# Taking the reciprocals of the attention denominators in two column halves, one per step

## The chip, the cores and the metric

One core of one Trainium2 chip runs the whole program. The metric is the device time of one execution in microseconds (us); less is better. Engines carry the names of the profile: PE is TensorE (matmuls), DVE is VectorE, ACT is ScalarE, POOL is GpSimd, SP is SyncE, which issues most of the DMAs.

## What is computed

The input `x` holds 8 images of 256 channels by 64 x 64 pixels. Cut to what matters here, the reference does this:

```
x = x + conv_ref(ln_c(x))          # mixer: layer norm over channels, then linear attention
t = to_tokens(x)
t = t + ffn_ref(ln_t(t))           # 8 experts, each token goes to one, capacity 1.25
x = from_tokens(t)

# inside conv_ref
qkv = conv1x1(x); agg = conv1x1_grouped(conv5x5_depthwise(qkv))
q, k, v = relu(q), relu(k), concat(v, ones)
vk  = einsum('bgdn,bgen->bgde', v, k)
out = einsum('bgde,bgen->bgdn', vk, q)
out = out[:, :, :8] / (out[:, :, 8:] + 1e-15)     # the denominators
out = batchnorm(conv1x1(out))
```

The change is about the division: each group of 8 channels has its own denominator at each pixel.

## The kernel before, in words

The program has three parts: mixer and dispatch (`mixer_and_dispatch`), the experts (`experts`, 71 blocks of 512 tokens) and the way back to channels by pixels (`finish`). The change lies in the first part, which takes the 8 images one after the other: the first 7 in a hardware loop (`more` is True: the next image's layer norm runs along), the last by itself (`more` is False).

For each image, q, k, v and their convolved forms are made in six chunks of channels; then comes the attention stage, which the function `image` (L106) writes out for all engines at once. It is called once per engine with a table `ph` of that engine's own functions, so the order of the calls in `image` is the order of the instructions in each engine's queue; a phase in which an engine has no part is `nothing`. The stage goes over s = 0 to 10 in steps. There are NT = 8 tiles of 512 pixels, and each step works on several tiles at different depths:

- `den` (L769 on PE, L946 on ACT): for each two tiles r, PE computes the 16 + 16 denominators of both tiles for all four channel quarters into one PSUM bank of 128 x 512, and ACT copies them, with 1e-15 added, to `den[r % 2]`, two buffers in the SBUF tensor `kt`. `den(0)` comes before the loop; `den(s // 2 + 1)` is called at the start of each even step.
- `recip` (L1141 on DVE): the reciprocal of `den`, in place (L1143); then `rec[r % 2]`, as a rounded part (a cast, L1144) and the rest (a subtraction, L1145). The last one adds to the semaphore `rec_done`. It is called in the even steps, after `mu`, one pair ahead of its use. `link` puts a wait for the instruction's own end behind it.
- `attend` (L782 on PE, L1147 on DVE): PE spreads the reciprocals of tile s to all channels by 2 x 4 matmuls (L787) into four banks `G`, after `rec_done` for pair s // 2; DVE multiplies each with q (L1150) into `ao[s % 2]`. There are three `G` banks, so PE's fourth pair of matmuls needs the bank that DVE's first product has emptied.
- `inverse`, `mu`, `norm`, `square`, `var` (only with `more`): the layer norm of the next image's tiles. PE averages (L639, L647, L655), ACT squares and takes the root (L893, L900), DVE subtracts, inverts and scales (L1069, L1074, L1078), POOL adds the two channel halves ahead of it (L555).
- `proj` (L790 on PE, L983 on ACT): the projection of tile s - 1, in four row blocks (L797 to L800). ACT evicts them to `y1` (L988); between the evictions stand the square, the root for the tile before (`root2`, L972) and the normalised rows (L979). After the fourth it makes `xb` for the next tile (`with_bias`, L965), which PE's next `proj` waits for. Two `T` banks alternate over the four row blocks and `var`.
- `moments`, `logit` (L1154, L1170 on DVE): mean and variance of tile s - 2 (L1159, L1163) and its gate logits.
- `count` on PE (L804, last matmul L814) and `rank` on DVE (L1189, first L1194): the place of each token of tile s - 3 in its expert's list. From there GpSimd scatters the rows (L588).

`count` and `rank` come last in a step, so DVE's first product of step s + 1 stands behind the rank, which waits for PE's count of step s.

Of the kernel before, what the change touches and what calls it, by code (L numbers as in the profile page):

```python
# [9 lines left out]
NT = NTOK // TILE  # L10
# [95 lines left out]
def image(ph, more):  # L106

    ph["tr"](0)
    ph["prep"](0)
    for t in range(NCHUNK):  # L110
        if t + 1 == NCHUNK:
            ph["fold"](0)
        ph["conv"](t, 0)
        if t + 1 == NCHUNK:
            ph["fold"](1)
        if t + 1 < NCHUNK and t + 1 != FIRST_Q:
            ph["qkv"](t + 1)
        ph["conv"](t, 1)
        if CHUNKS[t][0] == "k":
            ph["tr"](t + 1)  # L120
            ph["flush"](t)
        if CHUNKS[t][0] == "v":
            ph["flush"](t)
            if t + 1 == FIRST_Q:
                ph["qkv"](t + 1)
            ph["vka"](CHUNKS[t][1])
            if t + 1 == FIRST_Q:
                ph["prep"](t + 1)
            else:
                ph["tr"](t + 1)  # L130
    ph["out"]()
    ph["den"](0)
    ph["recip"](0)
    for s in range(NT + 3):
        if s % 2 == 0 and s + 2 < NT:
            ph["den"](s // 2 + 1)
        if s < NT:
            ph["attend"](s)
        if more and 1 <= s <= NT:
            ph["inverse"](s - 1)  # L140
        if more and s < NT:
            ph["mu"](s)
        if s % 2 == 0 and s + 2 < NT:
            ph["recip"](s // 2 + 1)
        if more and 1 <= s <= NT:
            ph["norm"](s - 1)
        if more and s == 0:
            ph["square"](s)
        if 1 <= s <= NT:
            ph["proj"](s - 1)  # L150
        if more and s < NT:
            ph["var"](s)
        if more and s > NT:
            for w in ((0, 1), (2, 3, 4, 5))[s - NT - 1]:
                ph["window"](0, w)
        if 2 <= s < NT + 2:
            ph["moments"](s - 2)
            ph["logit"](s - 2)
        if s >= 3:
            ph["count"](s - 3)  # L160
            ph["rank"](s - 3)
    if more:
        for w in (6, 7):
            ph["window"](0, w)


def psum_rings():

    def banks(more):
        main, turn = [], []  # L170
        ph = dict(inverse=nothing, square=nothing, recip=nothing, prep=nothing, out=nothing, vka=nothing, den=nothing,
                  moments=nothing, logit=nothing, count=nothing, rank=nothing,
                  mu=lambda u: main.append(("mu", u)), norm=lambda u: main.append(("norm", u)),
                  var=lambda u: turn.append(("var", u)),
                  window=lambda t, w: main.append(("qkv", t, w)),
                  qkv=lambda t: main.extend(("qkv", t, w) for w in range(NT)),
                  tr=lambda t: turn.extend(("tr", t, m) for m in range(NTR)),
                  conv=lambda t, half: turn.extend(("ct", t, p - 1) for p in range(4 * half, 4 * half + 4)
                                                   if p and CHUNKS[t][0] != "q"),
                  flush=lambda t: turn.append(("ct", t, 7)),  # L180
                  attend=lambda s: main.extend(("inv", s, c) for c in range(4)),
                  fold=lambda step: turn.extend(("fold", c) for c in range(4 * step)),
                  proj=lambda s: turn.extend(("proj", s, j) for j in range(4)))
        if more is None:
            lead_in(ph)
        else:
            image(ph, more)
        return main, turn

    lead, body, last = banks(None), banks(True), banks(False)  # L190
    return Ring(3, lead[0], body[0], last[0]), Ring(2, lead[1], body[1], last[1])


def mixer_and_dispatch(nc, keep, D):
# [8 lines left out]
    with ExitStack() as ctx:  # L203
# [8 lines left out]
        def sem(name):  # L212
            return ctx.enter_context(nc.semaphore(name))
# [57 lines left out]
        den = [kt[:, i * 512:(i + 1) * 512] for i in range(2)]  # L271
# [26 lines left out]
        den_full, den_out = sem("den_full"), sem("den_out")  # L298
# [303 lines left out]
        def _(pe):  # L602
# [69 lines left out]
            def one_image(b, more):  # L672
# [131 lines left out]
                def count(s):  # L804
# [4 lines left out]
                    for j in range(3):  # L809
# [5 lines left out]

                ln = norms(b)
                image(dict(ln, norm=nothing, qkv=qkv, tr=tr, prep=nothing, conv=conv, flush=lambda t_: turn_conv(t_, 7), vka=vka, fold=fold, out=out,
                           den=dens, recip=nothing, attend=attend, proj=proj, moments=nothing, logit=nothing, count=count,
                           rank=nothing), more)
# [55 lines left out]
        def _(act):  # L875
# [37 lines left out]
            def one_image(b, more):  # L913
# [84 lines left out]
                def moments(s):  # L998
                    if s + 1 == NT:
                        root2(s)  # L1000
                        rows(s)

                ln = norms(b)
                image(dict(ln, qkv=qkv, tr=tr, prep=prep, out=lambda: with_bias(0), vka=nothing, fold=fold, den=dens,
                           attend=nothing, proj=proj, moments=moments, logit=nothing, recip=nothing, count=nothing, rank=nothing,
                           flush=lambda t_: turned(act, b, t_, 7, 0, copy),
# [8 lines left out]
        def _(dve):  # L1015
            V = nc.vector
# [75 lines left out]
            def one_image(b, more):  # L1092
                here = [0]

                def link(ins):

                    here[0] += 1
                    ins.then_inc(chain, 1)
                    dve.wait_ge(chain, b * LINKS + here[0])
# [38 lines left out]
                        kv(CHUNKS[t_][1])  # L1138
                        V.memset(vta[:, :, :, 128:129], 1.0)

                def recip(r):  # L1141
                    dve.wait_ge(den_out, b * (NT // 2) + r + 1)
                    link(V.reciprocal(den[r % 2], den[r % 2]))  # L1143
                    link(V.tensor_copy(rec[r % 2][:, 0, :], den[r % 2]))  # L1144
                    V.tensor_tensor(rec[r % 2][:, 1, :], den[r % 2], rec[r % 2][:, 0, :], ALU.subtract).then_inc(rec_done, 1)  # L1145

# [42 lines left out]
                def rank(s):  # L1189
# [16 lines left out]

                ln = norms(b)
                image(dict(ln, qkv=qkv, tr=tr, prep=prep, out=nothing, vka=lambda h: kv(2 + h), fold=nothing, den=nothing, recip=recip,
                           attend=attend, proj=nothing, moments=moments, logit=logit, count=nothing, rank=rank,
                           flush=lambda t_: turned(dve, b, t_, 7, 1, copy),  # L1210
# [555 lines left out]
```

## Time and profile before

| | |
|---|---|
| median of 3 runs | 6154.21 us (6145.57 to 6160.24) |
| profiled execution | 6153.06 us, its span 6151.2 us |
| mean granted TensorE clock | 0.947 |
| busy, share of the span | PE 88%, DVE 57%, ACT 46%, POOL 39% |
| mixer, dispatch | 8 images, about 4160 us of the span |
| experts, way back | the remaining 1990 us |

The span runs from the first to the last instruction of the program. A busy share is taken over the whole span and says nothing of a single stage. In the rows below, times are in us from the start of the span, and what stands in brackets is the time that the engine stood idle before the instruction, with the instruction that ended it.

### The profile page before, as it was taken

Reading aid. Unit: us, or ns where it says so; the run is one execution under the profiler, and the core shown is the slowest. Engines: PE = TensorE matmul, PEld = TensorE weight load, DVE = VectorE, ACT = ScalarE, POOL = GpSimd, SP = SyncE. Lnnn points to the kernel's source line nnn. Section 1 sums busy time; section 2 is a strip of 40 time slices with the busy share of each in tenths; the row PEclk is TensorE's granted clock in tenths of the full one; section 3 lists DMA queues with packets and bytes.
Section 4 is the critical chain, followed back from the end, with each engine's and each line's share of the span. In section 5 each row is a group of like instructions: output and inputs, shape, how many; then the busy total and the mean of one; then the engine's idle time right before and its main releaser. Section 6 shows DMA issues by size and latency. Waiting matters only on the chain. (4 is left out here: it accounts for less than half of the span.)

```text
span 6151.2 us, 99062 instructions
## 1 busy us (share of the span) xinstructions
PE 5412.0 (88%) x33380; PEld 4492.1 (73%) x33380; DVE 3536.8 (57%) x5687; ACT 2853.0 (46%) x4642; POOL 2421.7 (39%) x1947
## 2 busy tenths in 40 slices
PE   6978898898998989889899798887999999999975
PEld 4766676776676777667667677766888888888864
DVE  4546556555655755655565565555666666666642
ACT  2333343433433434343344343435667666666742
POOL 2332432432333243243243323413655555556540
PEclk8999999999999999999899999998999999999986
DMA  5863324324323333332332432323444444444329
GB/s 162 244 188 102 122 92 129 119 77 140 130 96 127 104 108 114 121 113 95 125 126 82 134 109 87 129 86 134 156 148 150 159 156 151 152 157 134 114 90 399
DMA packets 481569, 824.33 MB, mean 134 GB/s; under 512 B 53181, under 2 KB 342022, under 8 KB 479104
## 3 DMA queue, kind: packets, MB, share of 16 engines
q1 hardware_dynamic: 424064, 698.98, 34.9%
q0 software_dynamic: 39680, 86.67, 4.3%
q10 hardware_dynamic: 17408, 33.56, 1.4%
q8 instruction: 208, 3.41, 0.2%
q14 instruction: 209, 1.71, 0.1%
HBM read 510.92 MB, written 331.11 MB: 137 GB/s over the span
## 5 line engine op out<-in xcount | busy, mean ns | idle before, releaser
L566 POOL TENSOR_TENSOR toep<-dwt,pwt 128x512 f32<-128x512 f32 x512 | 681.6, 1338 | 954.8 <-PE V L721 925.6
L1425 PE MATMUL H<-rowt,w 128*128 128x512 f32 x3408 | 842.1, 404 | 66.5 <-ACT hid L1494 58.1
L1425 PEld LDWEIGHTS H<-rowt,w 128*128 128x128 f32 x3408 | 647.2, 193 | 238.6 <-ACT hid L1494 79.1
L1437 PE MATMUL Y<-w,hid 128*128 128x256 f32 x6816 | 820.0, 280 | 0.0
L1437 PEld LDWEIGHTS Y<-w,hid 128*128 128x128 f32 x6816 | 807.5, 188 | 0.1
L721 PE MATMUL V<-conv_hi_a,toep_hi_a 128*128 128x256 f32 x2048 | 625.3, 305 | 130.6 <-issue 77.7
L666 PE MATMUL G<-xn,wq 128*128 128x512 f32 x1536 | 677.8, 598 | 13.2 <-ACT xn L908 11.8
L721 PE MATMUL V<-conv_in,toep_hi_a 128*128 128x256 f32 x2048 | 598.8, 292 | 0.0
L666 PEld LDWEIGHTS G<-xn,wq 128*128 128x128 f32 x1536 | 288.5, 191 | 356.4 <-issue 338.9
L721 PEld LDWEIGHTS V<-conv_hi_a,toep_hi_a 128*128 128x128 f32 x2048 | 399.2, 195 | 162.4 <-issue 154.1
L1384 POOL TENSOR_TENSOR res<-res,val 128x1024 f32<-128x1024 f32 x71 | 301.9, 4252 | 383.0 <-DVE val L1530 381.5
L1557 DVE TENSOR_TENSOR hid<-act_out,hid 128x512 fp32r<-128x512 f32 x568 | 371.3, 689 | 138.7 <-ACT hid L1494 138.5
L1493 ACT ACTIVATE act_out<-H,b 128x512 f32<-128x512 f32 x568 | 406.3, 715 | 62.9 <-PE H L1425 43.9
L1387 POOL DMA_INDIRECT y<-res,pick x284 | 374.5, 1319 | 135.9 <-issue 72.5
L1395 POOL DMA_INDIRECT res<-y,pick x284 | 324.3, 1142 | 242.9 <-DMA y<-res,pick 176.2
L1494 ACT ACTIVATE hid<-H,b 128x512 fp32r<-128x512 f32 x568 | 408.2, 719 | 0.0
L721 PEld LDWEIGHTS V<-conv_in,toep_hi_a 128*128 128x128 f32 x2048 | 399.7, 195 | 5.7 <-issue 5.7
L721 PE MATMUL V<-conv_hi_b,toep_hi_b 128*128 128x256 f32 x1024 | 320.6, 313 | 93.3 <-DVE conv_in L1122 32.5
L721 PE MATMUL V<-conv_hi_a,toep_lo 128*128 128x256 f32 x1344 | 394.5, 294 | 0.0
L1521 DVE TENSOR_TENSOR w<-w2s,w 128x2048 fp32r<-128x2048 f32 x71 | 176.3, 2483 | 340.5 <-ACT w L1467 340.5
L566 POOL TENSOR_TENSOR q<-dwt,pwt 128x512 f32<-128x512 f32 x176 | 227.4, 1296 | 349.4 <-PE V L721 348.9
L1085 DVE COPY grid<-G 128x512 f32<-128x512 f32 x192 | 133.0, 693 | 398.3 <-PE G L666 398.3
(206 smaller groups left out, 11627.9 us busy)
## 6 DMA issues: line engine op xcount, KB each, us to landing
spill<-grid SPq DMA_DIRECT2D x192, 578.0 KB, 2.8
conv_in<-spill SPq DMA_DIRECT2D x384, 289.0 KB, 4.8
w1s<-in_w SPq DMA_DIRECT2D x71, 1024.0 KB
w2s<-in_w SPq DMA_DIRECT2D x71, 1024.0 KB, 5.9
xt<-in_x SPq DMA_DIRECT2D x128, 512.0 KB, 3.8
slots<-q SPq DMA_DIRECT2D x81, 536.0 KB, 10.4
rows<-slots SPq DMA_DIRECT2D x71, 536.0 KB, 3.6
q_rows<-qe SPq DMA_DIRECT2D x128, 256.0 KB, 2.3
```

Source lines behind the costliest of these rows:

```text
L566: nc.gpsimd.tensor_tensor(matrices(n // 2)[0][:, n % 2, :, :].rearrange("p q (c s) -> p q c s", c=8), dwt[:, t_ % 2, g, :].rearrange("p (q ...
L666: last = mm(o[:, :], wq[:, k, t_, :], xn[:, k, w * TILE:(w + 1) * TILE], start=k == 0, stop=k == 1)
L721: last = mm(o[:, at:at + 256], w[:, n % 2, q, :], v[:, g, y:y + NB, x:x + NB], start=q + hw + hx == 0, stop=q + hw == 4)
L1384: nc.gpsimd.tensor_tensor(res[par][:, :, :], res[par][:, :, :], val[par][:, :, :], ALU.add).then_inc(added, 1)
L1387: nc.gpsimd.indirect_dma_start(out=D["y1"], out_offset=bass.IndirectOffsetOnAxis(ap=pick[(four + 2) % 4][:, j:j + 1], axis=0), in_=res[par ...
L1395: nc.gpsimd.indirect_dma_start(out=res[par][:, j, :], out_offset=None, in_=D["y1"], in_offset=bass.IndirectOffsetOnAxis(ap=pick[four][:, j ...
L1425: last = mm(Hb[f % 4][:, :], w1[par][hw][:, k, 128 * f:128 * f + 128], rowt[par][hx][:, k, :], start=k + hw + hx == 0, stop=k + hw == 2)
L1437: last = mm(Yb[i][:, 256 * (j % 2):256 * (j % 2) + 256], hid[par][hh][:, f, 128 * j:128 * j + 128], w2[par][hw][:, f, :], start=f + hh + h ...
L1493: A(act_out[:, f % 4, :], Hb[f % 4][:, :], ACT.Relu, bias=b1[par][:, f:f + 1])
L1494: A(hid[par][0][:, f, :], Hb[f % 4][:, :], ACT.Relu, bias=b1[par][:, f:f + 1]).then_inc(h_out[f % 4], 1)
L1521: V.tensor_tensor(w[1][:, :, :], src[:, :, :], w[0][:, :, :], ALU.subtract).then_inc((w1_lo, w2_lo)[layer], 1)
L1557: V.tensor_tensor(hid[par][1][:, f, :], act_out[:, f % 4, :], hid[par][0][:, f, :], ALU.subtract)\
```

## The change

The reciprocal of each `den` buffer is taken in two halves of 256 columns. The first half stays where the reciprocal was, in the even step, with the wait for the denominators. The second half, the cast and the subtraction go to the odd step that follows, at the same place (after `mu`, ahead of `norm`). Before the loop both halves of the first pair run in a row. The first half has no `link`.

```diff
     ph["den"](0)
-    ph["recip"](0)
+    for half in range(2):
+        ph["recip"](0, half)
     for s in range(NT + 3):
...
-        if s % 2 == 0 and s + 2 < NT:
-            ph["recip"](s // 2 + 1)
+        if s // 2 * 2 + 2 < NT:
+            ph["recip"](s // 2 + 1, s % 2)
         if more and 1 <= s <= NT:
             ph["norm"](s - 1)
...
-                def recip(r):
-                    dve.wait_ge(den_out, b * (NT // 2) + r + 1)
-                    link(V.reciprocal(den[r % 2], den[r % 2]))
+                def recip(r, half):
+                    part = den[r % 2][:, 256 * half:256 * half + 256]
+                    if half == 0:
+                        dve.wait_ge(den_out, b * (NT // 2) + r + 1)
+                        V.reciprocal(part, part)
+                        return
+                    link(V.reciprocal(part, part))
                     link(V.tensor_copy(rec[r % 2][:, 0, :], den[r % 2]))
                     V.tensor_tensor(rec[r % 2][:, 1, :], den[r % 2], rec[r % 2][:, 0, :], ALU.subtract).then_inc(rec_done, 1)
```

## Rows read from the trace of the kernel before

**Rows 1.** The page: busy time and share of the span by engine.

```profile
PE 5412.0 (88%) x33380; PEld 4492.1 (73%) x33380; DVE 3536.8 (57%) x5687; ACT 2853.0 (46%) x4642; POOL 2421.7 (39%) x1947
```

**Rows 2.** Windows, image 2, steps 1, 4, 5: us; PE, PEld, DVE, ACT, POOL; clock.

```profile
997.40:1014.50 17.10, 17.10 (x105) 12.66 (x105) 6.77 (x12) 5.08 (x10) 2.47 (x2) 0.91 0.18 59
...
1048.20:1064.85 16.65, 16.36 (x102) 13.12 (x100) 15.48 (x40) 5.63 (x13) 5.26 (x5) 1.00 0.29 96
1064.85:1081.08 16.23, 15.50 (x98) 12.75 (x98) 12.06 (x38) 9.38 (x19) 5.67 (x7) 1.00 0.51 157
```

**Rows 3.** DVE's timeline, second image, first products of steps 4 to 7.

```profile
1048.18 0.69 DVE L1150 TENSOR_TENSOR late<-q,G 128x512 f32<-128x512 f32 x1 [1.04 <-PE G L787]
...
1064.85 0.68 DVE L1150 TENSOR_TENSOR kt<-q,G 128x512 f32<-128x512 f32 x1
...
1070.75 1.22 DVE L1078 TENSOR_TENSOR xn<-xn,G 128x1024 f32<-128x1024 f32 x1 [0.57 <-PE G L655]
...
1079.69 0.19 DVE L1194 TENSOR_TENSOR small<-K,carry 128x32 f32<-128x32 f32 x1 [2.50 <-PE K L814]
...
1081.08 0.68 DVE L1150 TENSOR_TENSOR late<-q,G 128x512 f32<-128x512 f32 x1
...
1097.31 0.68 DVE L1150 TENSOR_TENSOR kt<-q,G 128x512 f32<-128x512 f32 x1
```

**Rows 4.** PE's timeline, second image: its waits in steps 3, 5 and 6.

```profile
1030.62 0.72 PE L787 MATMUL G<-rec_b,zeros_and_ones 128*128 128x512 f32 x2 [0.52 <-DVE kt L1150]
...
1033.08 2.05 PE L797 MATMUL T<-att_w,late 128*128 128x264 f32 x8 [0.67 <-ACT xb L965]
...
1065.58 0.74 PE L787 MATMUL G<-rec_a,zeros_and_ones 128*128 128x512 f32 x2 [0.90 <-DVE kt L1150]
...
1081.81 0.73 PE L787 MATMUL G<-rec_b,zeros_and_ones 128*128 128x512 f32 x2 [0.65 <-DVE late L1150]
```

**Rows 5.** ACT's timeline, second image, end of step 2 and start of step 3.

```profile
1027.23 0.30 ACT L972 ACTIVATE stat<-stat,eps 128x4 f32<-128x4 f32 x1 [3.97 <-DVE stat L1163]
...
1030.33 2.69 ACT L965 ACTIVATE xb<-xt,bias 128x256 f32<-128x256 f32 x4
```

**Rows 6.** DVE, groups of instructions: busy, mean ns, idle before; last L1029's own view.

```profile
L1143 DVE RECIPROCAL kt<-kt 128x512 f32<-128x512 f32 x32 | 107.1, 3346 | 119.7 <-ACT kt L950 119.7
...
L1145 DVE TENSOR_TENSOR rec_a<-kt,rec_a 128x512 fp32r<-128x512 f32 x16 | 11.1, 693 | 0.6
...
L1144 DVE CAST rec_a<-kt 128x512 fp32r<-128x512 f32 x16 | 6.8, 427 | 0.5
...
L1029 DVE RECIPROCAL bnr<-bnr x1: 1753/1753/1753, 19.3 to 19.3; 128x256 f32<-128x256 f32 x1
```

**Rows 7.** Timelines around step 1: PE in images 1, 4, 8; DVE in 2, 8.

```profile
493.51 0.73 PE L787 MATMUL G<-rec_a,zeros_and_ones 128*128 128x512 f32 x2 [1.30 <-DVE kt L1150]
...
1014.49 0.69 DVE L1150 TENSOR_TENSOR late<-q,G 128x512 f32<-128x512 f32 x1 [9.11 <-PE G L787]
...
2014.17 0.74 PE L787 MATMUL G<-rec_a,zeros_and_ones 128*128 128x512 f32 x2 [0.33 <-DVE kt L1150]
...
4036.14 3.35 DVE L1143 RECIPROCAL kt<-kt 128x512 f32<-128x512 f32 x1
...
4040.59 0.68 DVE L1150 TENSOR_TENSOR kt<-q,G 128x512 f32<-128x512 f32 x1
...
4041.32 0.96 PE L787 MATMUL G<-rec_a,zeros_and_ones 128*128 128x512 f32 x2 [4.31 <-DVE kt L1150]
```

**Rows 8.** Timelines of DVE and PE, second image, the first pair of tiles.

```profile
981.21 3.35 DVE L1143 RECIPROCAL kt<-kt 128x512 f32<-128x512 f32 x1 [15.03 <-ACT kt L950]
...
985.80 3.78 PE L787 MATMUL G<-rec_a,zeros_and_ones 128*128 128x512 f32 x8 [4.51 <-DVE rec_a L1145]
```

**Rows 9.** Timelines of POOL and DVE, second image, step 3: an addition beside a logit.

```profile
1040.45 1.28 POOL L555 TENSOR_TENSOR dwt<-xt 128x512 f32<-128x512 f32 x1 [14.90 <-DMA xt<-in_x]
...
1040.64 1.14 DVE L1178 TENSOR_TENSOR small<-small,gate_b 128x32 f32<-128x32 f32 x1
```

## The prediction, made before the change was run

> **What bounds the kernel now.** I read the page first: TensorE is busy for most of the span and VectorE for 57% of it [rows 1], so TensorE's order of work sets the time unless somebody makes it wait. The change touches only the attention stage of each image, so I cut that stage of the second image by step (a step runs from one first `ao` product on VectorE to the next). There the two engines change places: in step 4, which holds a reciprocal, VectorE is busy for 15.48 of 16.65 us; in step 5, which holds none, for 12.06 of 16.23 us [rows 2]. The table of windows therefore asks: does TensorE wait for VectorE in the steps around a reciprocal, and not in others?
>
> The periods on VectorE give a first answer. From first product to first product, step 4 takes 1064.85 - 1048.18 = 16.67 us, step 5 takes 16.23 and step 6, also without a reciprocal, 16.23 [rows 3]. So a reciprocal of 3.35 us, with a cast and a subtraction behind it, lengthens step 4 by only 0.44 us. Most of it lies in time in which VectorE would have waited anyway: in step 5 it stands idle 0.57 us ahead of the normalisation and 2.50 us ahead of the ranking, until TensorE's count arrives [rows 3]. At the end of each step the engines hand over to each other: count on TensorE, rank and the first product on VectorE, then the fourth product's matmul on TensorE, which needs the bank that the first product frees.
>
> TensorE's own waits, read next, say what is to be had [rows 4]. Ahead of that fourth matmul it waits 0.90 us after step 4, but 0.65 us after step 5, which had no reciprocal: 0.65 is the handover's floor. After step 2 it waits 0.52 us; no ranking is due there, so that wait has no floor. In step 3 it waits 0.67 us more for `xb`, from ScalarE. ScalarE is late because it sat idle 3.97 us in step 2 until VectorE's moments came; the copy `xb` stands behind that root in its queue and ends at 1030.33 + 2.69 = 1033.02, just ahead of the matmul at 1033.08 [rows 4, 5]. This pattern is the same in the first seven images.
>
> **The change part by part.** Durations: a reciprocal of 512 columns takes 3.346 us, one of 256 columns 1.753, the cast 0.427, the subtraction 0.693 [rows 6]. The even step loses 3.346 + 0.427 + 0.693 = 4.47 us and gets 1.75 back: -2.71. The odd step gets 1.753 + 0.427 + 0.693 = +2.87. So the load is not made the same: 15.48 becomes about 12.8 and 12.06 about 14.9. The heavy step is now the odd one. Two short reciprocals cost 3.506, that is 0.16 us more than the long one. The row of 256 columns is a single instruction on another tile. From below, the new ones could cost exactly half of 3.346 each; from above, no less than 3.346 each if the time did not go by columns. I take 1.753, the same operation at the same width, and keep the ends.
>
> The Trainium skill ("VectorE: DVE Perf Modes", the section on the TRN2 errata) holds that each operation reading SBUF pays a fixed extra latency, and advises tiles of 512 elements or more, which speaks against halving. By it alone, charging 0.16 us for all 32 pairs to the path, the sum below would be 3.8 us later; the trace agrees that a short one costs more than half, and no more than that.
>
> Term one, the seven images with a following one. Step 3: the waits of 0.52 and 0.67 go, since VectorE's moments in step 2 come 2.7 us earlier. `xb` then hangs on TensorE's last projection, not on the root: by the same 2.69 us copy it ends about 2.2 us earlier, ahead of a matmul that moves 1.19 us forward. So -1.19. Step 4: its period falls to that of steps 5 and 6: -0.44. Together -1.63, and times seven -11.4 us.
>
> Term two, step 1. Its products now come after half a reciprocal instead of a whole one with cast and subtraction. TensorE waited for the first of them 1.30 us in the first image and 0.33 in the fourth [rows 7]; elsewhere the view shows no wait: -1.6 us.
>
> Term three, the last image. It has no normalisation to fill the gap, and TensorE waits 4.31 us for the first product of step 1, which starts at 4040.59, right behind a reciprocal that began at 4036.14 [rows 7]. With 1.75 us in front it starts near 4037.9: -2.7 us.
>
> Term four, the first pair of tiles. Nothing covers that reciprocal: TensorE stands idle 4.51 us until it, the cast and the subtraction are done [rows 8]. Both halves run there one after the other: 8 x 0.16 = +1.3 us.
>
> What the odd steps take on costs nothing if these covers hold. Step 1: VectorE waits 9.11 us for TensorE at its end [rows 7]. Step 5: 0.57 + 2.50 = 3.07 us idle against 2.87, the tightest place, 0.2 us to spare [rows 3]; if that cover is gone, each microsecond shows seven times. Step 3: the same order, and TensorE also computes a pair of denominators at its end, over which the ranking runs. Queued behind the moved work on VectorE stand the normalisation, the moments, the logits and the rank; ScalarE's root, its third eviction and TensorE's variance wait for the moments. In step 5 these come about 2.87 - 0.57 = 2.3 us later, which the same root took in step 2 without more than the waits above. The reciprocals' consumer, the attend matmul of the next even step, waits one semaphore as before; it used to have almost a step in hand and now has half. The wait for ScalarE's denominators stays with the first half, in the same place. No DMA is moved, and neither SP's nor GpSimd's queue is passed.
>
> Sum: -11.4 - 1.6 - 2.7 + 1.3 = -14.4 us. The profiled execution took 6153.06 us, 1.2 below the median of the three runs, 6154.21; 6153.06 - 14.4 = 6138.7, so **6139 us**.
>
> **Rivals.** *The odd step becomes the bound.* While GpSimd adds the halves of the next tile for 1.28 us, a VectorE instruction that ran beside it took 1.14 [rows 9], where others of its size and kind take about 0.19 [rows 3]: 0.95 lost. The cast and the subtraction now run in odd steps, nearer to such an addition. If one loses 0.95 us beyond today's losses in steps 3 and 5, step 5 has only 0.2 to spare and step 3 about as much: 0.75 x 2 x 7 = 10.5 us back, 6139 + 10 = 6149. For it: 0.2 us is little. Against: today's losses already lie in these steps, and the addition follows the product of the mean by a transfer, so it should fall behind the subtraction. Chance 0.20. The Trainium skill ("SBUF — State Buffer", the section on the two separate sides) describes such a stall: a port pair shared by VectorE and GpSimd, locked for a whole instruction. The two rows agree: the stretched instruction ends with the addition.
>
> *A reciprocal's time does not go by its columns* (slower). Place: the first pair, on the path eight times, and step 5. With a half of h us, the first pair costs 8 x (2h - 3.35); step 5's 0.2 us is used up near h = 1.95, and from there steps 3 and 5 cost 14 x (h - 1.95). Against terms one to three, 15.7 us, it decides from about h = 2.3: 8 x 1.25 + 14 x 0.35 = 14.9. At h = 3.35 it is 26.8 + 19.6 - 15.7 = +31, or 6184. The 256-column row speaks against; it is one instruction. Chance 0.05.
>
> *The gain is absorbed*: a transfer later in the image is due at its old time, or the stage's end waits for something else; 6154. Against: the next image's windows, transfers and matrices all start from this stage's end. Chance 0.07.
>
> *More is gained.* In step 1 to 2 TensorE's granted clock averages 0.91 over 17.10 us [rows 2], after a stage start full of waits. If fewer waits bring the full level back earlier, up to 0.09 x 17.10 = 1.5 us an image can be had; at half of that, -6: 6133. Chance 0.16.
>
> **How the numbers follow.** My forecast gets 0.52. About 0.2% (12.3 us, 6141.9 and below) is what a measurement of this kernel can tell from no change. The forecast lies only 3 us beyond it, so I give 0.08 of its 0.52 to "within". Faster: 0.44 + 0.16 = 0.60. Same: 0.08 + 0.20 + 0.07 = 0.35. Slower: 0.05. The range runs from 6127, the rival with more gained at its full 12 us, to 6151, past the bounded odd step by 2 us; it leaves out the absorbed and the slower case, 0.12, and some of the tails.
>
> **What would show it.** Right: reciprocals of 128x256 at 1.75 us, 64 of them; no wait for `xb` at the start of step 3's projection; TensorE's wait after step 4 down from 0.90 to about 0.65; the 4.31 in the last image down to about 1.6; VectorE busier in odd than in even steps. Wrong: a new wait of TensorE in steps 5 or 6 above 0.65, the rank of odd steps no longer waiting for the count, or halves above 2 us.

## The result, and the profile after

The changed kernel takes 6124.95 us (median of 7 runs, 6111.77 to 6130.86), the kernel before, run beside it, 6148.07 (6141.20 to 6160.24). The ratio is 0.9964, with a 95% interval from 0.9951 to 0.9978. Two later comparisons gave 0.9948 (0.9932 to 0.9963) and 0.9945 (0.9932 to 0.9959). So by the ratios the change saves 22 to 34 us. The forecast was 6139, -14.4 us against the profiled execution: the sign was right, the size was not, and 6124.95 lies below the range's low end of 6127. Of the 14 us between 6139 and 6124.95, 5 are the kernel before itself, 6148.07 in this comparison against the 6153.06 that the forecast counted from; nearly 9 are the gain, 23.1 us between the medians against 14.4.

The reciprocals first, in VectorE's groups of instructions (busy us, mean ns of one, idle before):

```profile
L1146 DVE RECIPROCAL kt<-kt 128x256 f32<-128x256 f32 x32 | 55.9, 1747 | 118.9 <-ACT kt L951 118.9
L1148 DVE RECIPROCAL kt<-kt 128x256 f32<-128x256 f32 x32 | 55.4, 1730 | 0.0
```

And the first pair of tiles of the second image on VectorE's timeline (start, duration):

```profile
980.92 1.75 DVE L1146 RECIPROCAL kt<-kt 128x256 f32<-128x256 f32 x1 [14.64 <-ACT kt L951]
982.59 1.69 DVE L1148 RECIPROCAL kt<-kt 128x256 f32<-128x256 f32 x1
984.32 0.43 DVE L1149 CAST rec_a<-kt 128x512 fp32r<-128x512 f32 x1
```

A half takes 1.73 to 1.75 us, as assumed. What [rows 8] could not show: the second half starts 1.67 us after the first, before the first has ended, since nothing waits between them. From the first half to the cast it is 3.40 us; in every image before, the cast began 3.39 us after the start of the long reciprocal. Halving costs nothing here.

Then TensorE's timeline at the end of step 2 and the start of step 3 of the second image, which answers to [rows 4]:

```profile
1026.24 0.48 PE L801 MATMUL T<-gx,xb 128*128 128x136 f32 x2
1026.65 0.64 PE L648 MATMUL T<-toep,mean_w 128*32 128x128 f32 x16
1027.22 2.25 PE L788 MATMUL G<-rec_b,zeros_and_ones 128*128 128x512 f32 x8
1029.43 1.10 PE L640 MATMUL G<-dwt,mean_w 128*128 128x512 f32 x2
1030.36 1.94 PE L798 MATMUL T<-att_w,late 128*128 128x264 f32 x8
```

The waits of 0.52 and 0.67 us are gone; no bracket is left. For comparison the same stretch before, of which [rows 4] held only the two waits:

```profile
1027.27 0.48 PE L800 MATMUL T<-gx,xb 128*128 128x136 f32 x2
1027.86 0.64 PE L647 MATMUL T<-toep,mean_w 128*32 128x128 f32 x16
1028.43 1.67 PE L787 MATMUL G<-rec_b,zeros_and_ones 128*128 128x512 f32 x6
...
1031.31 1.10 PE L639 MATMUL G<-dwt,mean_w 128*128 128x512 f32 x2
```

From the last projection matmuls to the first of the next projection it was 1033.08 - 1027.27 = 5.81 us; now it is 1030.36 - 1026.24 = 4.12. That is 1.69 us less where the brackets show 1.19. Two things make up the rest. A bracket counts from the end of the matmul before, and matmuls that do not wait overlap (now the variance starts at 1026.65, before 1026.24 + 0.48): from L787 to L639 it is 2.88 us with a bracket of 0.52, and 2.21 without it, 0.67 less; from there to the projection it is 1.77 us with a bracket of 0.67, and 0.93 without it, 0.84 less. And a wait too short for a bracket stood ahead of the variance: 0.59 us from L800 to L647, now 0.41. The Trainium skill ("Perfetto Trace Analysis", on the instructions of the Tensor Engine) says that the end of a matmul in a profile is estimated from its size and not observed. The brackets here, each too small by 0.15 to 0.17 us, fit that; no run shows the true ends.

Last, the windows of steps 4 and 5 (length; busy PE, PEld, DVE, ACT, POOL; clock), which answer to [rows 2]:

```profile
1045.36:1061.60 16.24, 16.24 (x102) 13.13 (x100) 13.27 (x38) 8.16 (x17) 5.25 (x5) 1.00 0.38 125
1061.60:1077.83 16.23, 15.58 (x99) 12.75 (x98) 13.99 (x41) 6.94 (x15) 5.67 (x7) 1.00 0.40 121
```

And from the timelines TensorE's wait after step 4 and VectorE's for the count of step 5, which answer to [rows 4] and [rows 3]:

```profile
1062.33 0.72 PE L788 MATMUL G<-rec_a,zeros_and_ones 128*128 128x512 f32 x2 [0.65 <-DVE kt L1155]
...
1076.44 0.19 DVE L1199 TENSOR_TENSOR small<-K,carry 128x32 f32<-128x32 f32 x1 [1.07 <-PE K L815]
```

Step 4 fell from 16.67 to 16.24 us and the wait from 0.90 to 0.65, both as forecast. VectorE is now busier in the odd step, 13.99 to 13.27. The gap is smaller than forecast (14.9 to 12.8): in step 4 a small instruction, 0.17 us by itself, took 0.62 beside GpSimd's addition, and step 5 no longer holds such a stretched one. Before, it held this one, which takes 0.19 us elsewhere (VectorE's timeline of the kernel before):

```profile
1075.11 0.95 DVE L1181 TENSOR_TENSOR ktf<-small,stat 128x32 f32<-128x32 f32 x1
```

Those 0.76 us are most of why step 5 has 1.07 us of cover left and not the 0.2 that the prediction worked out.

Where the time went, from the starts of VectorE's first products, over all images: steps 2 to 4 of the first seven images lost 7 x 2.23 = 15.6 us, their steps 0 and 1 4.8, the last image 4.4 (from 91.38 to 86.99 us). Together 24.8 us out of the attention stages (862.5 to 837.8).

### The profile page after: what moved, and what is told of

Same layout as the page of the kernel before. It is cut to its first block and busy times, and to the rows that moved or that the text cites. A ratio compares the mean times of both kernels' runs of the same rounds, so it can differ in the third digit from the quotient of the medians.

```text
span 6119.7 us, 99094 instructions
## 1 busy us (share of the span) xinstructions
PE 5399.8 (88%) x33380; PEld 4489.1 (73%) x33380; DVE 3530.8 (58%) x5719; ACT 2853.3 (47%) x4642; POOL 2412.7 (39%) x1947
```

## The experiments

Each kernel was timed in five rounds against the kernel before. Where nothing else is said, the diff is against the changed kernel. The table gives the ratio and, for the second image, the lengths of steps 2 to 6 from first product to first product; the other images with a successor agree within 0.1 us, except where the text says so.

```
run                          ratio (95%)              step 2  3      4      5      6
before                       1                        15.40  18.29  16.67  16.23  16.23
the change                   0.9964 (0.9951..0.9978)  14.53  17.36  16.24  16.23  16.23
e1_both_halves_even          1.0007 (0.9992..1.0022)  15.42  18.29  16.67  16.23  16.23
e2_tail_to_odd               0.9975 (0.9963..0.9988)  14.53  18.08  16.24  16.23  16.23
e3_all_to_odd                0.9967 (0.9953..0.9981)  14.53  17.66  16.24  16.67  16.23
e5_equal_halves              0.9942 (0.9922..0.9963)  14.53  17.37  16.24  16.23  16.24
e7_change_again              0.9948 (0.9932..0.9963)  14.54  17.37  16.24  16.23  16.23
e11_change_beside_it         0.9945 (0.9932..0.9959)  14.53  17.36  16.23  16.23  16.23
e4_late_rank                 0.9945 (0.9929..0.9962)  14.53  17.36  15.57  15.77  16.03
e6_rank_after_moments        1.0161 (1.0144..1.0178)  14.54  17.37  15.43  18.26  20.95
e8_rank_and_scatter_later    1.0040 (1.0026..1.0053)  14.53  17.37  15.43  15.45  15.42
e9_same_without_change       1.0088 (1.0072..1.0104)  15.40  18.27  16.69  15.41  15.42
e10_rank_later_till_step8    0.9940 (0.9926..0.9954)  14.53  17.37  15.43  15.43  15.41
```

**Is it the halving or the moving?** Theory A: the gain is TensorE's waits for VectorE at the start of odd steps, so only work that leaves the even step counts. First, both halves back in the even step:

```diff
-        if s // 2 * 2 + 2 < NT:
-            ph["recip"](s // 2 + 1, s % 2)
+        if s % 2 == 0 and s + 2 < NT:
+            for half in range(2):
+                ph["recip"](s // 2 + 1, half)
```

> Both halves, the cast and the subtraction stay in the even step; only the halving is left of the change. Theory A (the gain comes from work moved out of the even step, because TensorE waits for VectorE at the start of odd steps): no gain, ratio to the kernel before 0.999 to 1.001; in the images with a following one, step 2 lasts 15.4 us and step 3 18.3 as before, step 4 16.7; in the last image step 0 lasts 7.4. Theory B (halving itself pays, since the second half starts before the first has ended and one wait for an instruction's own end is dropped): steps 2 to 4 shorten by the 2.2 us an image of the changed kernel, ratio about 0.996 to 0.997.

The ratio is 1.0007 and every step is as before: halving alone gives nothing. One row stands out. In the first image's step 4 the subtraction began just after the start of GpSimd's addition (VectorE's and GpSimd's timelines):

```profile
542.56 1.76 DVE L1151 TENSOR_TENSOR rec_b<-kt,rec_b 128x512 fp32r<-128x512 f32 x1
...
542.50 1.27 POOL L557 TENSOR_TENSOR dwt<-xt 128x512 f32<-128x512 f32 x1 [3.64 <-DMA xt<-in_x]
```

It took 1.76 us instead of 0.69, and that step 17.74 instead of 16.67: all 1.07 us reached the path. So the collision that I had priced as a rival is real. The kernel before has one too, in the first image's step 0 (VectorE's and GpSimd's timelines):

```profile
491.08 1.78 DVE L1145 TENSOR_TENSOR rec_b<-kt,rec_b 128x512 fp32r<-128x512 f32 x1
...
491.03 1.28 POOL L555 TENSOR_TENSOR dwt<-xt 128x512 f32<-128x512 f32 x1 [19.26 <-DMA xt<-in_x]
```

That step lasted 11.92 us there and 10.73 in this run, so most of the 1.30 us that TensorE waited in the first image before [rows 7] was this collision. In the changed kernel no subtraction met an addition: in each of its three executions all 32 take 0.692 to 0.693 us on average.

Second, only the cast and the subtraction move:

```diff
                 def recip(r, half):
-                    part = den[r % 2][:, 256 * half:256 * half + 256]
                     if half == 0:
                         dve.wait_ge(den_out, b * (NT // 2) + r + 1)
-                        V.reciprocal(part, part)
+                        link(V.reciprocal(den[r % 2], den[r % 2]))
                         return
-                    link(V.reciprocal(part, part))
```

> The reciprocal stays whole in the even step; only the cast and the subtraction (1.12 us) move to the odd one. Theory A, with the sizes read from periods: step 2 needs 0.87 us of relief to reach 14.53, so it gets there; step 3 falls from 18.3 to about 17.6, as xb still comes some 0.2 us late; step 4 falls to 16.23. That is 1.9 to 2.1 us an image in steps 2 to 4, nearly the whole 2.2. In the last image step 0 shortens by 1.1 instead of 2.5 us. In all 15 to 18 us, ratio 0.997 to 0.9976. Rival (the relief counts microsecond by microsecond): 1.12 of 2.72 us moved, so two fifths of the gain, about 10 us, ratio 0.9985.

Steps 2 and 4 reach the changed kernel's lengths with 1.12 of its 2.7 us of relief; step 3 does not, 18.08 where I expected 17.6. TensorE's timeline at its start:

```profile
1017.24 1.10 PE L640 MATMUL G<-dwt,mean_w 128*128 128x512 f32 x2
1018.78 1.60 PE L798 MATMUL T<-att_w,late 128*128 128x264 f32 x6 [0.44 <-ACT xb L966]
```

The wait for `xb` is still there, 0.44 us of 0.67. Counted from step 2's first product, `xb` is done 1.08 us earlier (after 17.45 instead of 18.53), and TensorE has itself moved forward by the 0.87 us of step 2: 0.67 - (1.08 - 0.87) = 0.46. In the last image step 0 shortens by 0.92 us (7.36 to 6.44). So relief does not count microsecond by microsecond: the product needed 0.87 us, `xb` needs more.

Third, all of it in the odd step (against the kernel before):

```diff
-        if s % 2 == 0 and s + 2 < NT:
+        if s % 2 == 1 and s + 1 < NT:
             ph["recip"](s // 2 + 1)
```

> Whole reciprocal, cast and subtraction move to the odd step: the even step loses 4.47 us, the odd one gets 4.47. Theory A: steps 2 and 4 last 14.5 and 16.23 as in the changed kernel; the odd steps now run out of cover: in the changed kernel VectorE still waits 0.74 us (step 3) and 1.07 us (step 5) for the count, and 1.75 us more come in. The variance matmul waits for ScalarE's third eviction, which stands behind the root for the late moments, so step 3 gets 0.7 to 1.0 us and step 5 0.4 to 0.8 us longer than in the changed kernel: 17.36 to about 18.2, 16.23 to about 16.8. In all 8 to 13 us slower than the changed kernel, 10 to 17 faster than before. Rival (odd steps have cover for all of it): as fast as the changed kernel. Rival (odd steps take over the whole load): step 5 lasts 16.7 or more and step 3 above 18.3, no faster than before.

Steps 3 and 5 grow by 0.3 and 0.44 us against the changed kernel. For step 5 that is as expected, for step 3 less (0.7 to 1.0), and both are far below the 1.6 us of load that was added. In step 5 ScalarE's root waited until the late moments, and its third eviction reached TensorE's variance late, which then pushed the count, the rank and the product (TensorE's timeline):

```profile
1070.03 0.65 PE L647 MATMUL T<-toep,mean_w 128*32 128x128 f32 x16 [0.22 <-ACT late L988]
1071.52 1.65 PE L787 MATMUL G<-rec_b,zeros_and_ones 128*128 128x512 f32 x6
1073.96 0.73 PE L787 MATMUL G<-rec_b,zeros_and_ones 128*128 128x512 f32 x2 [0.80 <-DVE late L1150]
```

So the odd step covers all of 2.87 us, but not all of 4.47. The last image gains instead: its step 0 falls to 2.91 us, and its stage from 86.99 to 85.49. By the ratio the run is about 20 us faster than the kernel before, where I had expected 10 to 17, and against the changed kernel's two later runs its 0.9967 is not clearly slower. So most of the gain comes without halving anything.

**Is it the equal load?** Two halves, one per step, sound like an even load. It is not even, since cast and subtraction go to the odd step whole. Here they are halved too:

```diff
+                    cols = slice(256 * half, 256 * half + 256)
...
                         dve.wait_ge(den_out, b * (NT // 2) + r + 1)
-                        V.reciprocal(part, part)
+                        link(V.reciprocal(part, part))
+                        link(V.tensor_copy(rec[r % 2][:, 0, cols], part))
+                        V.tensor_tensor(rec[r % 2][:, 1, cols], part, rec[r % 2][:, 0, cols], ALU.subtract)
                         return
```

> Cast and subtraction are halved too and follow their own half, so that even and odd steps get the same share, 2.2 us each. Theory A (only TensorE's waits count, and the changed kernel has none left in steps 2 to 4 but the handover): steps 2 to 5 last 14.53, 17.36, 16.24 and 16.23 as in the changed kernel, ratio to the kernel before 0.996 to 0.9975. Alone the first pair, which nothing covers, gets longer by some 0.3 us an image, for two more short instructions and their waits. Rival (an equal load is what pays): steps 3 and 5 get shorter still by up to half a microsecond each.

Every step is as in the changed kernel. The first pair takes 5.00 us from its first half to the end of the second subtraction instead of 4.55 in the run of the change beside it, 0.15 more than expected. An equal share shows no further gain: what counts here is that neither step makes TensorE wait.

**What is left, and is the change still worth it without it?** The 0.65 us at the start of steps 5 to 7 were read as a handover: count, rank, product, fourth attend matmul. The next run puts the rank behind the products of the following step.

```diff
             ph["attend"](s)
+        if s >= 4:
+            ph["rank"](s - 4)
...
             ph["count"](s - 3)
-            ph["rank"](s - 3)
+    ph["rank"](NT - 1)
```

> The changed kernel, and the ranking of a tile moves behind the four products of the next step, so that TensorE's fourth attend matmul no longer waits for count, rank and product one after the other. Theory A (the 0.65 us left at the start of steps 5 to 7 is this handover, and a wait costs its visible length and 0.2 us for filling the matmul pipeline again): steps 4, 5 and 6 fall from 16.23 to 15.3 to 15.5 us, step 3 stays at 17.4 since the denominators cover its rank; with the step after them 25 to 30 us less than the changed kernel over seven images, 1 to 3 in the last; ratio to the kernel before 0.991 to 0.993. Rival (another wait is late next, xb or VectorE's own load): steps stay at 16.0 or above and the ratio at 0.995 to 0.9965.

The handover wait is gone, but the steps stop at 15.57, 15.77 and 16.03. The rank now delays the moments, so `xb` is late next, here in step 6 on TensorE's timeline:

```profile
1070.77 1.60 PE L800 MATMUL T<-att_w,kt 128*128 128x264 f32 x6 [0.34 <-ACT xb L968]
```

The ratio cannot be told from the changed kernel's. Putting the rank behind the moments instead should cure that:

```diff
             ph["moments"](s - 2)
+        if s >= 4:
+            ph["rank"](s - 4)
+        if 2 <= s < NT + 2:
             ph["logit"](s - 2)
         if s >= 3:
             ph["count"](s - 3)
-            ph["rank"](s - 3)
+    ph["rank"](NT - 1)
```

> The changed kernel with the ranking of a tile moved into the next step, behind the moments and ahead of the logits, instead of behind the products as in the run before. There TensorE's handover wait was gone, but the moments came 1.4 us later, ScalarE's root and with it xb, which TensorE waited 0.34 us for. Theory A: with the moments ahead of the rank that wait goes too; step 4 lasts 15.3 to 15.6, step 5 15.3 to 15.6 (was 15.77), step 6 15.4 to 15.8 (was 16.03); ratio to the kernel before 0.993 to 0.9945. Rival: xb hangs on TensorE's last projection and ScalarE's copy of 2.7 us, no matter when the moments come; then steps 5 and 6 stay at 15.8 and 16.0.

It was about 100 us slower than the kernel before. Step 4 is as expected; steps 5 and 6 last 18 and 21 us, in most images the other way round. TensorE waits there for GpSimd (TensorE's timeline, then GpSimd's):

```profile
1085.62 1.13 PE L643 MATMUL G<-dwt,mean_w 128*128 128x512 f32 x2 [2.77 <-POOL dwt L559]
...
1078.16 0.20 POOL L586 COPY ktf<-tid 128x16 f32<-128x16 f32 x1 [18.78 <-DVE sidx L1212]
...
1083.29 0.98 POOL L592 DMA_INDIRECT slots<-ktf,sidx  x1 [0.30 <-issue]
1084.27 1.29 POOL L559 TENSOR_TENSOR dwt<-xt 128x512 f32<-128x512 f32 x1
```

GpSimd's queue takes the scatter, which waits for the rank, ahead of the next addition of halves, which TensorE's mean needs. I had moved the rank past that queue without looking at it. But that is only part of the loss: against the change, run beside it, the stages sum to 37 us more (877.3 to 839.9), and the seven stretches from one image's last first product to the next image's first to 101 us more (2875 to 2774). The next run moves the scatter a step later as well (against this run):

```diff
-                for s in range(NT + 3):
+                for s in range(NT + 4):
...
-                    if s < 3:
+                    if s < 4:
                         continue
-                    u = s - 3
+                    u = s - 4
```

> As the run before last (rank behind the moments), with GpSimd's scatter moved one step later as well, so that its addition for the next tile no longer stands behind a scatter that waits for the late rank. Theory A (the 100 us lost there are TensorE's waits of 2.8 and 3.8 us for GpSimd's addition, and what follows from them): steps 4, 5 and 6 last 15.3 to 15.6 us, ratio to the kernel before 0.9915 to 0.994, 10 to 25 us less than the changed kernel. Rival (the late moments or the rank itself were the cause): step 5 stays above 17 and the run is slower than before.

Steps 4 to 6 are at 15.4 us in all seven images: the stages sum to 821.5 us, so the scatter's place in GpSimd's queue had cost 56 us there, and 20 more in the stretches. And yet the kernel is slower than before: the stretch from the last step's product to the next image's first, about 397 us in the kernel before, is still about 408 (2855 us over the seven). TensorE's timeline in steps 9 and 10 shows the first waits of it, each for a rank that VectorE makes only behind the moments of the same step:

```profile
1124.74 0.37 PE L812 MATMUL K<-chosen,zeros_and_ones 128*128 128x32 f32 x1 [4.34 <-DVEq L1210]
1137.63 0.25 PE L812 MATMUL K<-chosen,zeros_and_ones 128*128 128x32 f32 x1 [1.79 <-DVEq L1210]
```

Beside it ran the same kernel with the change undone (against that run):

```diff
-        if s // 2 * 2 + 2 < NT:
-            ph["recip"](s // 2 + 1, s % 2)
+        if s % 2 == 0 and s + 2 < NT:
+            ph["recip"](s // 2 + 1)
...
-                def recip(r, half):
+                def recip(r):
```

> The same with the change undone: whole reciprocal, cast and subtraction in the even step, rank and scatter later. Theory A: steps 2 and 3 last 15.4 and 18.3 as in the kernel before, since no rank is on their path; step 4 has 4.47 us more on VectorE than a step without a reciprocal, so VectorE is late for the first product of step 5 and step 4 or 5 lasts 0.3 to 1.0 us longer than in the run beside it. The change is then worth about 2 to 3 us an image here too: 15 to 25 us slower than the run beside it, ratio to the kernel before 0.995 to 0.9975. Rival (with the handover gone VectorE's even load no longer matters): as fast as the run beside it.

It lost 25 us (6183.69 to 6158.35), and in the stage 3.1 us an image in steps 2 to 4 where the change gives 2.2 otherwise. Step 4 shows why: with the handover gone, VectorE's load is the next limit, 16.69 to 15.43, and TensorE waits for VectorE twice, 0.50 us for the rank and 0.38 for the first product. Last, ranks late only as far as step 8 (against e8):

```diff
-        if s >= 4:
+        if 4 <= s <= NT:
             ph["rank"](s - 4)
...
-    ph["rank"](NT - 1)
+        if s >= NT:
+            ph["rank"](s - 3)
```

> The late rank and scatter only for the tiles whose steps run at full load: in steps 4 to 8 the rank of the tile before stands behind the moments, from step 8 on each tile's rank follows its count at once, as in the kernel before. In the run with all ranks late, TensorE waited 4.3 and 1.8 us in steps 9 and 10 for ranks that VectorE made too late for the next count, and each following image started some 10 us later. Theory A: steps 4 to 6 stay at 15.4 to 15.5 us, and the stretch from the last step to the next image returns from 408 us to 394 to 400; ratio to the kernel before 0.991 to 0.994, 10 to 25 us less than the changed kernel. Rival (GpSimd's scatters end too late for the next image's matrices): the stretch stays at 404 or more, the ratio above 0.996.

> The changed kernel once more, on the chip of the run beside it, for their difference. Ratio to the kernel before 0.9945 to 0.997; steps 2 to 5 at 14.53, 17.36, 16.24 and 16.23 us as in every run of it.

The waits of steps 9 and 10 are gone, and with them 69 us of the stretches (2855 to 2786): the late ranks of the last steps were most of what was left of e6's loss. The stages sum to 820.0 us against 840.2 in the changed kernel beside it, and the whole takes 6091.34 against 6091.94: no difference. The stretch between stages sums to 2786 against 2767 us. That stretch varies by several microseconds from image to image in every run, so whether the 20 us are truly given back in it, and to what, stays open. It beats the kernel before, and I cannot say that it beats the change.

Beside e5 and e6 the change itself was run again:

> The changed kernel once more, beside the other two on the same chip. Theory A: the stage's steps are again 14.53, 17.36, 16.24 and 16.23; steps 0 and 1 together 26.3 to 27.4 according to when TensorE's full clock comes back; ratio 0.9955 to 0.9975. If the gain were chance of the stretches outside the stage, steps 2 to 4 would stay and the ratio would leave that interval.

Steps 2 to 6 of the change agree within 0.02 us in three executions, so the gain in the stage is no chance. The ratio, 0.9948, lies below the 0.9955 to 0.9975 that I expected, though its interval reaches into it. The stages give 22 to 25 us in the three executions; of the 32 and 34 us of the two later ratios some 10 us therefore lie outside the stages, and what they come from is open.

## Why the prediction missed

**What held.** TensorE sets the pace and waited for VectorE at the start of odd steps; the waits of 0.52 and 0.67 went and 0.90 became 0.65; step 4 fell to 16.24; the odd steps' cover held, in step 5 with 1.07 us left where 0.2 had been worked out; the heavy step is now the odd one; no new wait appeared in steps 2 to 7 (in step 1 TensorE waits 0.25 us for GpSimd's addition, in one image). No rival that costs time came: the collision did not move into the odd steps, a half takes 1.75 us, and the gain was not absorbed.

**Term one was mis-sized**, and this is the step that failed first. The prediction put "Step 3: the waits of 0.52 and 0.67 go ... So -1.19". Steps 2 and 3 lost 0.87 + 0.93 = 1.80 us, because the brackets are smaller than what a wait costs the sequence (0.67 and 0.84 us), because a wait of 0.18 us ahead of step 2's variance carries no bracket, and because the row block behind the wait for `xb` took another 0.10 us (1.88 from L797 to L798, now 1.78). With -0.43 for step 4 (forecast -0.44) the term is 15.6 us, not 11.4. The kernel before shows the right price itself, at the start of step 2, where the same matmuls run without these waits (TensorE's timeline):

```profile
1013.72 2.24 PE L787 MATMUL G<-rec_b,zeros_and_ones 128*128 128x512 f32 x8
1015.92 1.10 PE L639 MATMUL G<-dwt,mean_w 128*128 128x512 f32 x2
1016.86 1.94 PE L797 MATMUL T<-att_w,kt 128*128 128x264 f32 x8
```

From start to start that is 2.20 and 0.94 us against 2.88 and 1.77 with the waits, 1.51 instead of 1.19. Pricing them so would have avoided most of the error.

**Term two, step 1, was mis-sized** too: -1.6 forecast. Steps 0 and 1 of the first seven images lost 4.8 us in the first profile, 2.7 and 2.3 in the two later ones (191.4 before; 186.6, 188.8, 189.1). Only two images showed a bracket, and most of the longer one was the collision shown at e1. In the others the products now come as fast as TensorE delivers, and that goes with its granted clock, which differs from image to image. Windows of steps 0 and 1 (length, busy, clock), the changed kernel's first and seventh image, then the seventh of the kernel before:

```profile
479.60:505.92 26.32, 22.64 (x133) 16.36 (x133) 15.87 (x22) 6.49 (x12) 2.55 (x2) 0.87 0.24 78
3507.27:3534.67 27.40, 23.97 (x133) 17.29 (x133) 16.23 (x22) 6.49 (x12) 2.54 (x2) 0.82 0.22 72
```

```profile
3526.50:3554.00 27.50, 24.07 (x133) 17.15 (x133) 15.98 (x21) 6.50 (x11) 2.81 (x2) 0.82 0.22 72
```

At the same mean clock of 0.82 only 0.1 us of gain is left. What the first profile shows beyond the two later ones is luck, and why the clock rises earlier in some images stays open.

**Term three, the last image, missed the clock.** -2.7 forecast, -4.4 measured. Step 0 became 2.53 us shorter (7.36 to 4.83), near the forecast. The wait for the first product fell from 4.31 to 0.59 us, further than the 1.6 worked out, since the fourteen matmuls ahead of it took 6.18 us at a mean granted clock of 0.53 where they had taken 5.05 at 0.72; in the two later executions it is 1.49 and 1.48. But what follows got faster too. Windows of the first row block of the projection behind that wait (length, busy, clock), first the kernel before, then the changed one, then the run with only cast and subtraction moved, where the wait was 2.88 us:

```profile
4042.09:4046.02 3.93, 3.93 (x15) 3.22 (x14) 0.97 (x2) 0.00 (x0) 0.00 (x0) 0.62 0.00 0
```

```profile
4013.77:4016.23 2.46, 2.46 (x16) 2.19 (x14) 2.46 (x3) 0.00 (x0) 0.00 (x0) 1.00 0.00 0
```

```profile
4011.06:4014.51 3.45, 3.45 (x15) 2.90 (x14) 1.84 (x4) 0.00 (x0) 0.00 (x0) 0.71 0.00 0
```

Behind the wait of 4.31 us the granted clock averaged 0.62, behind that of 2.88 us 0.71: for a part of the stretch it stood at the lower of its two levels (1.2 of 2.4 GHz). Behind the short one it was full, and so it was behind waits of 1.49, 1.48 and 2.32 us in e7, e11 and e5. That is 3.93 - 2.46 = 1.47 us, which the sum had put at nothing. My rival "more is gained" had a clock in it, at step 1, at half of its possible size.

**Term four, the first pair, was too dear:** +1.3 forecast, +0.1 measured, since unlinked halves overlap: 8 x (3.40 - 3.39) us from the trace. Run e1 bears the halving and nothing else, at 1.0007 (0.9992 to 1.0022); its steps are as before, and the ratio by itself could not tell the 5 us of 32 x 0.16 from nothing. The advice to keep tiles of 512 elements or more, which the Trainium skill gives ("VectorE: DVE Perf Modes", on the TRN2 errata), would have put the sum later; these rows show no price for it in this place.

In sum 15.6 + 4.8 + 4.4 - 0.1 = 24.7 us against 14.4, and the measured medians differ by 23.1. The profiled spans differ by more, 31.5 us; the rest of that lies outside the stages, where the change touches only the first pair. That the sum and the medians agree within 2 us is in part luck, as terms two and three hang on the clock. It is chance, too, on which side of the range's end the time fell: from the 6148.07 of this comparison the forecast gain alone would have come to 6133.7, inside the range, with the same terms mis-sized.

## What to carry to other kernels

Price a wait by the period, from start to start: compare the step, or the few instructions around the wait, to the same ones without it. The idle time in the brackets left out a third of what went away here. An uneven load cost nothing here as long as no hand-over waited for it; ask at which hand-overs another engine waits, and move work to where its own engine waits. Before an instruction is made later, list every queue that stands behind it: the late rank took TensorE's handover wait away, but its scatter stood in GpSimd's queue ahead of an addition, which cost 56 us in the stages, and the last steps' late ranks cost 69 more behind them. And a saving in one stage of a kernel this long may not show in the whole: the 20 us that e10 took out of the stages did not.

## What the runs showed of the hardware that was not expected

Two reciprocals with no wait between them overlap: the second starts 1.67 us after the first, which takes 1.75. In two places a subtraction with two SBUF operands started 0.05 or 0.06 us after the start of a GpSimd addition of 1.28 us, and ended only after it: 1.78 and 1.76 us instead of 0.69; in the second the step grew by the same 1.07. An idle time of 4.3 us on TensorE cost another 1.5 us after it, through the granted clock; ones of 0.6, 1.5 and 2.3 us in the same place cost none.
